# Fetching one of 128 tiles of table rows by SyncE, a row at a time

## The edit

In each full turn of the loop GpSimd leaves out the last tile of the last quarter of the eighth group. SP, in steps 1 to 6 of the turn, reads the tile's 128 indices one by one from SBUF into a register and starts a DMA of one 1 KB row for each, into a buffer `xr`. VectorE does the products of that tile from `xr` in three instructions of their own, and those of the other three tiles as before.

```diff
+            xr = s2("xr", [P, D])
+            xr_in, sp_went_on = sem("xr_in"), sem("sp_went_on")
@@ SP
+                        def fetch_rows(i, s):
+
+                            a, b = (P * n // 6 for n in (s - 1, s))
+                            if s == 1:
+                                sp.wait_ge(src_in[1], 16 * i + 16)
+                                sp.sem_inc(sp_went_on, 1)
+                                if not isinstance(i, int) or i > 0:
+                                    sp.wait_ge(mid_done, 32 * i)
+                                    sp.sem_inc(sp_went_on, 1)
+                            for p in range(a, b):
+                                row = sp.value_load(src_s[1][p:p + 1, BLK * GT - 1:BLK * GT])
+                                sp.dma_start(xr[p:p + 1, :], h_table[bass.ds(row, 1), :]).then_inc(xr_in, 16)
@@ SP step, at its end
+                            if 1 <= s <= 6 and (not isinstance(i, int) or i < NG // 8):
+                                fetch_rows(i, s)
@@ GpSimd step
+                                    if (s, q, pos) == (7, 3, 3):
+                                        continue
                                     pool.indirect_dma_start(xs[v][:, q, pos, :], None, h_table,
@@ VectorE
-                        def messages(g, v, k, q):
+                        def messages(g, v, k, q, i, s):
                             dve.wait_ge(w_mm, 4 * g + q + 1)
                             full = not isinstance(g, int) or g < NG - 1
-                            dve.wait_ge(xs_in[v][q], 64 * k + 64 if full else ...)
+                            here = (48 if (s, q) == (7, 3) else 64) if full else ...
+                            rows = (64 * SUBS - 16) * i + 64 * (s // 2) + here if (v, q) == (1, 3) else 64 * k + here
+                            dve.wait_ge(xs_in[v][q], rows)
                             since(dve, y_mm, 4 * g + q - 3)
-                            products(dve, w_ps[q % 2][:, :, :, :].rearrange("p a h n -> p (a h) n"), xs[v][:, q, :, :], mid[q][:, :, :]).then_inc(mid_done, 1)
+                            w = w_ps[q % 2][:, :, :, :].rearrange("p a h n -> p (a h) n")
+                            n = SUBS
+                            if (s, q) == (7, 3):
+                                n = SUBS - 1
+                                dve.wait_ge(xr_in, 16 * P * i + 16 * P)
+                                products(dve, w[:, n:SUBS, :], xr[:, None, :], mid[q][:, n:SUBS, :])
+                            products(dve, w[:, 0:n, :], xs[v][:, q, 0:n, :], mid[q][:, 0:n, :]).then_inc(mid_done, 1)
```

More of the change, by code:

```diff
@@ L1149, in select @@
                                               sh_s[half][:, at:at + SUBS, :, None].to_broadcast((P, SUBS, 4, RANKS)), ALU.mult).then_inc(sel_done, 1)
-                        def messages(g, v, k, q):
+                        def messages(g, v, k, q, i, s):
                             dve.wait_ge(w_mm, 4 * g + q + 1)
                             full = not isinstance(g, int) or g < NG - 1
-                            dve.wait_ge(xs_in[v][q], 64 * k + 64 if full else 64 * k + 16 * len([p for p in range(SUBS) if g * GROUP + WINDOW_AT[p] * WIN < E]))
+                            here = (48 if (s, q) == (7, 3) else 64) if full else 16 * len([p for p in range(SUBS) if g * GROUP + WINDOW_AT[p] * WIN < E])
+                            rows = (64 * SUBS - 16) * i + 64 * (s // 2) + here if (v, q) == (1, 3) else 64 * k + here
+                            dve.wait_ge(xs_in[v][q], rows)
                             since(dve, y_mm, 4 * g + q - 3)
-                            products(dve, w_ps[q % 2][:, :, :, :].rearrange("p a h n -> p (a h) n"), xs[v][:, q, :, :], mid[q][:, :, :]).then_inc(mid_done, 1)
+                            w = w_ps[q % 2][:, :, :, :].rearrange("p a h n -> p (a h) n")
[5 more added lines that the diff above has]
+                            products(dve, w[:, 0:n, :], xs[v][:, q, 0:n, :], mid[q][:, 0:n, :]).then_inc(mid_done, 1)
                         def place(c):
@@ L1216, in step @@
                             select(g, v, half, r, i, 0)
-                            messages(g, v, k, 0)
+                            messages(g, v, k, 0, i, s)
                             if r == 2 and exists(cA):
@@ L1220, in step @@
                             select(g, v, half, r, i, 1)
-                            messages(g, v, k, 1)
+                            messages(g, v, k, 1, i, s)
                             if exists(b - 2):
@@ L1227, in step @@
                             select(g, v, half, r, i, 2)
-                            messages(g, v, k, 2)
+                            messages(g, v, k, 2, i, s)
                             if r == 3 and exists(cA):
@@ L1231, in step @@
                             select(g, v, half, r, i, 3)
-                            messages(g, v, k, 3)
+                            messages(g, v, k, 3, i, s)
                             if r == 2 and exists(cA):
```

## The program it belongs to

```python
h0 = x0 @ W_lin1_0 * z * inv_m
h1 = jnp.einsum('nuc,uv->nvc', x1, W_lin1_1) * z[:, :, None] * inv_m
hid = jax.nn.silu(edge_length_embedded @ fc_w0 / np.sqrt(NB))
w = hid @ fc_w1 / np.sqrt(RN)
xs0 = h0[edge_src]          # 200000 edges, 6250 nodes, 256 floats a row with xs1
xs1 = h1[edge_src]
midA = wA * xs0 * sh0
midD = wD * jnp.einsum('euc,ec->eu', xs1, sh1) * INV_SQRT3
midB = (wB * xs0)[:, :, None] * sh1[:, None, :]
midC = wC[:, :, None] * xs1 * sh0[:, None, :]
y0 = jax.ops.segment_sum(mid0, edge_dst, num_segments=Nn) * inv_nb
y1 = ...                     # the same of mid1
# then: two small products, layer norm, top-2 of 8 experts (256x256, gelu), residual sums
```

## Where the time went without the edit

| what | value |
|---|---|
| median of 3 runs | 2202.77 us (2202.62 to 2205.88) |
| profiled execution | 2203.81 us, its span 2202.1 us |
| busy: PE, DVE, POOL, ACT | 93%, 77%, 72%, 34% of the span |
| mean granted clock of PE | 0.973 of full speed |
| DMA, mean over the span | 122 GB/s |
| from one block's `S` (L1164) to the next one's | 1023.80 to 1106.30 us; a turn of the loop is two blocks |
| first-layer products of PE (L925) in the middle | start at 1025.76, 1050.99, 1070.21, 1089.22, 1108.26 us |

### Its profile

How to read it: one execution, slowest core, us unless ns; L and a number is a source line. 1 busy time by engine, 2 the same in 40 slices (tenths; PEclk the granted TensorE clock), 3 DMA queues, 4 the chain that set the end, 5 groups by cost and what they waited for, 6 DMA issues and landing times.

```text
span 2202.1 us, 57166 instructions
## 1 busy us (share of the span) xinstructions
PE 2042.2 (93%) x22533; PEld 1518.0 (69%) x22533; DVE 1698.9 (77%) x3233; ACT 741.9 (34%) x1078; POOL 1580.6 (72%) x1623
## 2 busy tenths in 40 slices
PE   3767899999999999999999999999999999999998
PEld 3545577777677677677676677677777677677687
DVE  7467777877877877877877878877877887877763
ACT  2411233433433333433433333333333433433332
POOL 6277777777777777777777777777777777777720
PEclk9788799999999999999999999999999999999999
DMA  8743334434434434434434434434434434434410
GB/s 272 231 133 112 117 110 127 121 110 126 121 110 126 124 111 126 125 108 127 122 109 128 122 110 125 124 110 127 123 109 125 125 110 124 123 110 126 118 49 9
DMA packets 124725, 267.91 MB, mean 122 GB/s; under 512 B 36039, under 2 KB 62063, under 8 KB 124239
## 3 DMA queue, kind: packets, MB, share of 16 engines
q0 software_dynamic: 76912, 213.62, 33.5%
q1 hardware_dynamic: 46288, 50.15, 7.3%
q10 hardware_dynamic: 1264, 0.53, 0.1%
HBM read 244.77 MB, written 19.40 MB: 120 GB/s over the span
## 4 chain that ended last, share of the span: by engine, by line
PE 39%; POOL 31%; issue 13%; DVE 9%; ACT 2%; DMA 0%; POOLq 0%; DVEq 0%; ACTq 0%
POOL xs L769 31%; PE w_ps L935 7%; PE e_ps L564 7%; PE y_ps L657 5%; PE y_ps L655 4%; PE pair L489 4%; PE pair L532 3%; DVE mid L649 2%; PE pair L533 2%; PE pair L534 2%; DVE mid L648 2%; PE pair L925 2%; PE pair L501 1%; PE pair L497 1%; ACT L794 1%
## 5 line engine op out<-in xcount | busy, mean ns | idle before, releaser
L769 POOL DMA_INDIRECT xs<-h_table,src_s x1564 | 1543.5, 987 | 477.6 <-issue 467.6
L647 DVE TENSOR_TENSOR mid<-w_ps,xs 128x512 f32<-128x512 f32 x392 | 269.5, 687 | 328.3 <-PE w_ps L935 213.6
L935 PE MATMUL w_ps<-fc_s,hid 64*128 64x256 f32 x3136 | 459.1, 413 | 1.1 <-ACT hid L794 1.1
L564 PE MATMUL e_ps<-w_s,g_s 128*128 128x256 f32 x1568 | 395.7, 395 | 1.1 <-DVE X_last L638 0.7
L648 DVE TENSOR_TENSOR mid<-w_ps,xs 128x768 f32<-128x768 f32 x392 | 370.9, 946 | 0.0
L649 DVE TENSOR_TENSOR mid<-w_ps,xs 128x768 f32<-128x768 f32 x392 | 370.9, 946 | 0.0
L564 PEld LDWEIGHTS e_ps<-w_s,g_s 128*128 128x128 f32 x1568 | 286.1, 193 | 119.3 <-issue 86.6
L935 PEld LDWEIGHTS w_ps<-fc_s,hid 64*128 64x128 f32 x3136 | 277.9, 191 | 121.2 <-issue 87.2
L657 PE MATMUL y_ps<-mid,sel 128*32 128x128 f32 x9408 | 338.0, 278 | 0.0
L655 PE MATMUL y_ps<-mid,sel 128*32 128x256 f32 x3136 | 256.0, 399 | 82.8 <-DVE mid L649 73.4
L657 PEld LDWEIGHTS y_ps<-mid,sel 128*32 128x32 f32 x9408 | 280.4, 112 | 71.2 <-issue 5.6
(11 more groups left out here) (128 smaller groups left out, 1745.9 us busy)
## 6 DMA issues: line engine op xcount, KB each, us to landing
xs<-h_table,src_s POOLq DMA_INDIRECT x1564
xnT<-xnT_d SPq DMA_DIRECT2D x25, 256.0 KB
e_s<-in_e SPq DMA_DIRECT2D x196, 32.0 KB
xnT_d<-xnT_p SPq DMA_DIRECT2D x24, 256.0 KB, 3.0
h_table<-hrow SPq DMA_DIRECT2D x24, 256.0 KB, 2.8
X<-in_x SPq DMA_DIRECT2D x24, 256.0 KB
out<-X SPq DMA_DIRECT2D x24, 256.0 KB, 2.4
X_all<-in_x POOLq DMA_DIRECT2D x6, 896.0 KB, 15.6
```

The costliest lines, as they stand in the source:

```text
L564: last = pe.matmul(e_ps[:, t, :], g_s[e % 2][:, m, t * P:(t + 1) * P], w2_s[:, e, m, :], start=(m == 0), stop=(m == 1))
L647: dve.tensor_tensor(mk[:, :, 0:8:7, :], wk[:, :, 0:2, :], x_rows[:, :, None, 0:MUL].to_broadcast((P, n, 2, MUL)), ALU.mult)
L769: pool.indirect_dma_start(xs[v][:, q, pos, :], None, h_table, bass.IndirectOffsetOnAxis(ap=src_s[half][:, r * GT + q * SUBS + pos:r * GT + ...
L935: last = pe.matmul(w_ps[q % 2][:, par, h, :], hid[v][at, h, q * P:(q + 1) * P], fc1_s[at, :], start=True, stop=True)
```

## On the chip

The edit cost 2.8% of the run time.

| | before | after |
|---|---|---|
| median | 2202.69 us (2201.21 to 2205.88, 4 runs) | 2264.08 us (2260.6 to 2266.57, 4 runs) |
| span of the profiled execution | 2202.1 us | 2260.8 us |
| mean granted clock of TensorE | 0.973 | 0.951 |

The ratio is 1.0276 (95% interval 1.0257 to 1.0294): the kernel is 61 us slower. The loss lies in the turns: from the store of step 3 in one turn to the store of step 3 ten turns later it is 1649.8 us before (337.38 to 1987.17 us) and 1710.1 us after (334.64 to 2044.71 us), so a turn went from 165.0 to 171.0 us.

The account below looks back on a forecast made before the run. GpSimd was taken to set the loop's pace, TensorE close behind: 12 gathers fewer at 1.29 us give 15.4 us, less about 1 us for coupling, VectorE's additions nothing, SP keeping up. Predicted 2189 us, range 2184 to 2212.

Parts of the forecast that it names:

- GpSimd sets the pace: GpSimd in the loop: 1.29 us a gather, one fewer in each of 12 turns, 15.4 us off its path.
- coupling: Allowance of about 1 us taken off the gain expected from the gathers left out on GpSimd.
- A row costs SyncE about 1.05 us: SyncE per row: register load of 464 ns and DMA issue spaced 0.53 us, about 1.05 us with the step between.
- 134 us of rows fit into a turn of 165 us: SyncE over a turn: 128 rows take 134 us of 165 us, so it has the time on average.
- The tight place is the fourth step: SyncE after step 3's store: 21 rows, then block loads until about 1187; TensorE needs them at 1190.8, 1 to 2 us left.
- VectorE's extra instructions count as nothing: VectorE: three more instructions a turn, a few tenths of a us, counted as nothing since it idles 328.3 us.
- The strongest way to the other side: SyncE at 1.35 us a row: 173 us of rows a turn, some 2440 us; slower by over 0.2% given 0.26.
- 1.2 us a row: SyncE's milder case of dearer rows: nothing yet lost but a us or so a turn.

## Review

### Why the prediction was wrong

The forecast was 2189 us, range 2184 to 2212, and the kernel took 2264.08 us. Main cause of the measured outcome: SyncE does its work in program order, and in step 3 of each turn it waited some 9 us for the data of a store before it fetched the rows that stand behind that store. From the store on it had 86 rows and a block's loads to issue, 91 us of unbroken work (1017.85 to 1108.9 us in one turn), and the last row landed 3.2 us after VectorE wanted it, 35.7 us in all in 11 turns. The pause that this made on TensorE was followed by some 10 us at the lower of its two clocks, which cost some 43 us more. With only the order turned round in that one step, rows before store, the kernel took 2188.05 us.

- *GpSimd sets the pace, and a gather less a turn gives 15 us, 14 after coupling.* Nearly right. With the gather left out and nothing put in its place the kernel took 2190.07 us, a ratio of 0.9945 (0.9926 to 0.9964): 12 us. The forecast time was that of a kernel in which SyncE is never late.
- *A row costs SyncE about 1.05 us.* Right, a little high: a register load of 500 ns at the median, an issue of 258 ns, 0.99 us from row to row. The Trainium skill, "DMA: Bandwidth & Descriptors", section "Latency and other measured facts", puts the floor of such a register load at about 600 ns. The loads of this kernel lie below it, 284 ns at the least and 500 ns at the median, and the measurement decides.
- *134 us of rows fit into a turn of 165 us.* True and of no use. After the change SyncE still has idle time in every turn, some 9 us before the store of step 3 and some 15 us before step 1's load of node factors, but both lie before the stretch that decides.
- *The tight place is the fourth step, where the next block's edge inputs go out; 1 to 2 us are left.* This is the step that failed. That place held: the inputs were out 25.5 us after the store (1017.85 to 1043.34 us), against some 27 reckoned (with 21 rows in step 3, which has 22), and no wait for edge inputs shows in the changed kernel. But the sum stopped there. The rows of steps 4, 5 and 6 were never set against their own deadline. Carried on, it runs: before the change it is 90.8 us from the store of step 3 to VectorE's products of the eighth group's last quarter (994.78 to 1085.53 us in one turn). SyncE needs 91 us to the last row and another for its landing. That is over 1 us too late by the old pace, and in the turn measured after the change, where VectorE was ready 89.1 us after the store, it was 2.9 us too late. With the prediction's own 1.05 us a row the 86 rows alone are 90.3 us, with the loads still to add, so the trace of the kernel before was enough to see it.
- *VectorE's extra instructions count as nothing.* Right: the reordered kernel has them and reaches 2188.05 us.
- *The strongest way to the other side is a row of 1.35 us, and 2440 us.* The direction of the risk was right, SyncE, but not its form: not its rate over the turn, but the place of its idle time. At the rate measured, only the order made it late. Even 1.2 us a row was to lose no more than a us or so a turn; in this order 0.99 us a row lost 6 us a turn (165.0 to 171.0 us).
- *What a late row costs* had no term at all. It is more than the wait. TensorE, idle 4.57 us where it was idle 1.60 us before, then worked at a granted clock of 0.51, its 1.2 GHz level, for 9 us, and so in each of the 11 turns. With TensorE kept busy through that pause by 11 matmuls on zeros, rows just as late, the clock stayed at 1.00 and the kernel took 2220.83 us instead of 2264.08. So of the 76 us between the change and its reordered form (2188.05 us) about 43 us were the clock and about 33 us the wait. The Trainium skill, "TensorE: Matmul & The Clock Gate", section "Part 1: The HAM clock gate (the "warmup" mystery)", says that the throttled clock is the default state and that activity releases it. The trace agrees: 0.51 after the idle 4.57 us, and 1.00 where zero matmuls filled them.

A second load was pressed by the same order. With the rows fetched but used by nobody, and all tiles gathered, the kernel took 2218.27 us: now the edge inputs of step 7, issued behind the last row, kept TensorE waiting 14.9 us in 10 waits. With rows before store in that kernel too it took 2205.18 us. A remainder of about 6 us against its before (ratio 1.0027, 1.0013 to 1.0042) is not explained: traffic, issuing and a slightly lower granted clock (0.970 against 0.973 in the mean) are candidates, and no run parts them.

### What to carry to other kernels

An engine that only issues transfers has a program order like any other: check each of its deadlines from the last wait that can hold it up, not its load averaged over a turn. Put work whose inputs are ready ahead of a wait for another engine's result, so that the wait's idle time is used; here the order of two statements was worth 76 us, five times the 15 us that the moved gathers were to gain. When TensorE is close to the bound, count a new pause twice: once as the wait, and once for the stretch at the lower clock that may follow.

### What the runs showed of the hardware that was not expected

- A pause of 4.57 us on TensorE was followed by 9 us at a granted clock of 0.51, and the like in each of 11 turns cost 43 us in all, about 4 us a turn. At the same place of the kernel before, the pauses of ten turns, 1.2 to 1.6 us, left the clock at 1.00, and those of the first and the last turn, 3.0 and 3.2 us, were each followed by 10 us at 0.50. The length of the pause does not settle it alone: in the reordered kernel one of ten pauses of 1.6 us at this place (before 1409.4 us) was followed by 6.8 us at the lower clock, the other nine were not.
- Matmuls with a zero left operand, added to open sums, held the clock at 1.00 through the same wait, and 132 of them made the kernel 43 us faster.
- Register loads of one index from SBUF took 284 to 680 ns, median 500 ns, and the issue of a 1 KB row 258 ns, where the issues of larger loads by the same engine in the same loop took 330 to 430 ns.
